# Attention value products in four 32-column tiles instead of two 64-column tiles, on 8 cores

**Profiler page.** How to read it: one execution, slowest core, us unless ns; L and a number is a source line. 1 busy time by engine, 2 the same in 40 slices (tenths; PEclk the granted TensorE clock), 3 DMA queues, 4 the chain that set the end, 5 groups by cost and what they waited for, 6 DMA issues and landing times.

```text
span 3229.0 us, 66951 instructions; the slowest of 8 cores (3220.6 to 3229.0 us)
## 1 busy us (share of the span) xinstructions
PE 3100.6 (96%) x23805; PEld 1275.3 (39%) x23805; DVE 2099.8 (65%) x2517; ACT 1860.5 (58%) x2762; POOL 291.5 (9%) x265
## 2 busy tenths in 40 slices
PE   4999949999999999999999999999899999999998
PEld 2444423333333333333333333333344444444444
DVE  5655447777877877877877788777563544444353
ACT  3466518888888888888888866676431222222121
POOL 3111100000000000000000034000100000000000
PEclk8999969999999999999999999999999999999999
DMA  5599631131131121221122120031121000010100
GB/s 158 178 281 278 201 111 41 43 89 56 48 99 45 52 91 47 73 73 58 57 73 73 47 64 12 8 99 34 50 69 40 20 32 28 21 40 21 40 8 20
DMA packets 77089, 232.35 MB, mean 72 GB/s; under 512 B 35040, under 2 KB 35168, under 8 KB 71136
## 3 DMA queue, kind: packets, MB, share of 16 engines
q1 hardware_dynamic: 63328, 181.92, 19.0%
q0 software_dynamic: 13440, 46.15, 4.1%
HBM read 181.50 MB, written 46.27 MB: 71 GB/s over the span
## 4 chain that ended last, share of the span: by engine, by line
PE 93%; DVE 2%; ACT 2%; DMA 1%; issue 1%; SPq 0%; DVEq 0%; ACTq 0%; POOL 0%; POOLq 0%
PE av L544 23%; PE ps L532 22%; PE ph L478 10%; PE psm L566 9%; PE pf_g L628 7%; PE pf_u L636 7%; PE pf_d L661 7%; PE pf_d L595 4%; PE pm L504 2%; ACT f_gT L782 1%; DVE wlo L914 1%; PE pm L510 1%; DMA msks<-msk 1%; PE pth L457 0%; PE ptl L460 0%
## 5 line engine op out<-in xcount | busy, mean ns | idle before, releaser
L914 DVE TENSOR_TENSOR wlo<-w 128x1024 bf16<-128x1024 f32 x1024 | 1266.8, 1275 | 394.5 <-ACT w L725 390.9
L725 ACT ACTIVATE w<-ps,cb 128x512 f32<-128x512 f32 x2048 | 1239.5, 688 | 404.9 <-PE ps L532 395.2
L532 PE MATMUL ps<-qq,hb 64*128 64x512 bf16 x6144 | 755.6, 379 | 2.1 <-ACT w L725 1.5
L544 PE MATMUL av<-w,vv 128*64 128x512 bf16 x4096 | 565.3, 396 | 0.0
L532 PEld LDWEIGHTS ps<-qq,hb 64*128 64x128 bf16 x6144 | 258.6, 94 | 451.4 <-issue 204.0
L769 ACT ACTIVATE f_sg<-pf_g,f_sc 128x512 f32<-128x512 f32 x128 | 87.9, 687 | 598.5 <-PE pf_g L628 598.3
L566 PE MATMUL psm<-w,onesb 128*32 128x512 bf16 x2048 | 328.1, 399 | 0.0
L544 PE MATMUL av<-wlo,vv 128*64 128x512 bf16 x2048 | 312.0, 378 | 8.0 <-DVE wlo L914 7.6
L544 PEld LDWEIGHTS av<-w,vv 128*64 128x64 bf16 x4096 | 185.6, 108 | 339.2 <-issue 217.9
L566 PE MATMUL psm<-wlo,onesb 128*32 128x512 bf16 x2048 | 314.0, 385 | 0.0
L628 PE MATMUL pf_g<-f_wg,f_xT 128*128 128x512 fp8e4 x1024 | 243.6, 381 | 1.4 <-ACT f_xT L758 1.4
(11 more groups left out here) (119 smaller groups left out, 2525.2 us busy)
## 6 DMA issues: line engine op xcount, KB each, us to landing
raw<-wgT SPq DMA_DIRECT2D x16, 2048.0 KB, 11.0
raw<-wuT SPq DMA_DIRECT2D x16, 2048.0 KB, 11.0
raw<-wdT SPq DMA_DIRECT2D x16, 2048.0 KB, 11.2
xa<-x_full SPq DMA_DIRECT2D x32, 512.0 KB, 12.3
h_d<-hst POOLq DMA_DIRECT2D x64, 256.0 KB, 8.2
hb<-h_d SPq DMA_DIRECT2D x8, 2048.0 KB, 10.8
rbc<-rc_d SPq DMA_DIRECT2D x64, 128.0 KB, 4.8
at_d<-ahl POOLq DMA_DIRECT2D x32, 256.0 KB, 2.8
```

Of the source, the lines that this page charges most:

```text
L532: mm = te.matmul(ps[2 * (it % 2) + hx][:], h[64 * hx:64 * hx + 64, hl, rc * 128:(rc + 1) * 128], q[64 * hx:64 * hx + 64, ql, sc * 512:(sc ...
L544: te.matmul(av[n % 2][64 * hx:64 * hx + 64, :], v[:, vl, rc, 64 * hx:64 * hx + 64], w[hx], start=(first and rc == 0), stop=(last and rc == ...
L725: ac.activation(w32[:, it % 4, 512 * hx:512 * (hx + 1)], ps[2 * (it % 2) + hx][:], AFT.Exp, bias=cb[:, p % 2, 2 * sc + hx:2 * sc + hx + 1] ...
L914: v.tensor_tensor(wlo[:, k, :], w32[:, k, :], w16[:, k, 1::2], ALU.subtract).then_inc(v_wl, 1)
```

**Timings so far.**

| what | before |
|---|---|
| median of three runs | 3230.49 us (3229.13 to 3231.26) |
| the profiled execution's own time | 3230.51 us |
| its span, slowest core | 3229.0 us |
| PE busy | 3100.6 us, 96% |
| DVE busy | 2099.8 us, 65% |
| ACT busy | 1860.5 us, 58% |
| chain that ended last: PE's share | 93% |
| of it `ps` L532, `av` L544, `psm` L566 | 22%, 23%, 9% |

**Computes.**

```python
h = jnp.einsum('bse,end->bsnd', x, proj_weight)
q = jnp.einsum('bsnd,ndh->bsnh', h, attn_weight)
scores = jnp.einsum('bsnh,brnh->bsnr', q, h) / head_dim
w = jax.nn.softmax(scores, axis=-1)
v = jnp.einsum('brnd,ndh->brnh', h, value_weight)
attn_out = jnp.einsum('bsnr,brnh->bsnh', w, v)
...
x = x + _L0_attn_ref(_layernorm(x, axis=-1), ...)
x = x + _L0_ffn_ref(_layernorm(x, axis=-1), ...)
```

**Patch.** Each value product is issued as four matmuls of 32 weight columns at four column positions, where it was two of 64 columns at two positions. Tiles 0 and 1 stream the first head's weights, tiles 2 and 3 the second's. The bytes written, the order of the passes and the waits stay as they were.

```diff
         def value(it, w, vl, first=False, last=False):
             n, rc, v = it // 32, it % 32, vv[(it // 128) % 2]
-            for hx in range(2):
-                te.matmul(av[n % 2][64 * hx:64 * hx + 64, :], v[:, vl, rc, 64 * hx:64 * hx + 64],
-                          w[hx], start=(first and rc == 0), stop=(last and rc == 31),
-                          tile_position=(0, 64 * hx))
+
+            for g in range(4):
+                te.matmul(av[n % 2][32 * g:32 * g + 32, :], v[:, vl, rc, 32 * g:32 * g + 32],
+                          w[g // 2], start=(first and rc == 0), stop=(last and rc == 31),
+                          tile_position=(0, 32 * g))
```

**Predicted.** TensorE was taken to bound the attention. Removing a tile-form change saves 31 to 51 us, added matmuls and loads cost 15 us: net 16 to 36, taken as 33, giving 3197 us, range 3165 to 3250.

**Outcome.** Change in run time: -1.7%.

The kernel after took 3175.11 and 3178.17 us against 3230.49 us before: ratio 0.9833, 95% interval 0.9812 to 0.9854, 1.7% faster. Executions in which the granted clock of a die fell are left out of all comparisons, and the one experiment whose profile has such a die is read on a core of the other.

The account below looks back on a forecast made before the run.

Parts of the forecast that it names:

- TensorE sets the pace, and a step of it saved is saved in the end: In the attention, TensorE has 93% of the chain of waits and batches follow without pause, so savings lie on the path.
- The change of form costs 0.06 to 0.10 us, 31 to 51 us in all: Between value products and sums, one change of tile form removed per batch saves 0.06 to 0.10 us, 31 to 51 us.
- Groups of four cost 5 ns more than pairs, 15 us in all: Six groups per batch, each of four narrow matmuls, step 5 ns slower than a pair, adding 15 us over 512 batches.
- The sum, 33 us saved, 3197 us: Whole kernel: net 16 to 36 us saved; 33 us taken since later loads also begin earlier, giving 3197 us.
- The way to the other side, four strided streams at once and many short instructions: Upper-half groups cost 18 ns more each, all six groups 15 ns: 83 us less 41, near 3257 us; slower chance 0.27.

**Why the prediction was right, and which term was mis-sized.**

The main cause: the change makes the value products and the sums one tile form (rows by columns of a tile), so that TensorE no longer changes form between them, and each change of form costs about 0.10 us on the engine that sets the pace. It happened 512 times, which makes 51 us of the saving. The kernel went from 3230.5 to 3175.1 and 3178.2 us. In each batch the value products run over the upper halves of `w`, then over the low halves `wlo`, and then come the sums. All four combinations of the two widths were measured (the two kernels with wide sums leave out the sums over the low halves, in as many groups of 512 elements):

| value tiles | sum tiles | time, us | low-half products to the sums, us |
|---|---|---|---|
| 64 columns (before) | 32 columns | 3229.1 to 3231.3 | 0.53 |
| 32 columns (after) | 32 columns | 3175.1, 3178.2 | 0.43 |
| 64 columns | 64 columns | 3171.1 to 3173.3 | 0.43 |
| 32 columns | 64 columns | 3226.8 to 3230.5 | 0.55 |

With 960 changes of form put into the old kernel by reordering alone it took 3326.6 us, 0.100 us for each; with that order in the new kernel, where no form changes, 3172.2 to 3174.4.

- **TensorE sets the pace, and a step of it saved is saved in the end.** Right. TensorE had 93% of the chain of waits before, was busy 59.7 us less afterwards, and the span fell by 55.4 us.
- **The change of form costs 0.06 to 0.10 us, 31 to 51 us in all.** Right, at the upper end. The time from the low-half products to the sums fell from 0.53 to 0.43 us; 512 x 0.10 = 51 us. The sign in the trace was the weight loads: within a form they run about 0.22 us ahead of their matmuls, at a change of form they start with them.
- **Groups of four cost 5 ns more than pairs, 15 us in all.** This is the term that was mis-sized, and its sign was wrong. The step of 0.24 us that it rests on came from two groups of sums, the first of which stood right behind a change of form, and 5 ns is less than time stamps of 0.01 us can tell. In the new kernel the four upper-half groups take 0.92 us where the pairs took 0.94, with narrow sums behind them and with wide ones: about 0.02 us less in each batch, some 10 us in all, instead of 15 us more. The two low-half groups take 0.43 us up to the sums, as two pairs do beside wide sums. Why the narrow groups step a little faster was not tested.
- **The sum, 33 us saved, 3197 us.** The direction and the mechanism were right, and the time lies inside the stated range of 3165 to 3250, which is wide. The saving was about 54 us (3230.5 less the mean of 3175.1 and 3178.2): the 15 us were charged for nothing, and the change of form stood at the upper end of its term. The reason given for taking 33 out of 16 to 36, that later loads also begin earlier, added nothing visible: the sums up to the scores take 0.57 us before and after.
- **The way to the other side, four strided streams at once and many short instructions.** It did not occur. An upper-half matmul lasted 393 ns with four streams and 396 with two, and 16 matmuls took 0.92 us where 8 had taken 0.94. Its sum also had a slip: 83 us less the 41 of the switch leaves 42, which ends near 3272 us and not 3257.
- **Not foreseen: a part is given back.** An undisturbed batch became 3.44 - 3.32 = 0.12 us shorter, which would be some 61 us over 512 batches. The attention, read by the start of the last sum, ended 2314.2 - 2262.4 = 51.8 us earlier. TensorE's wait for VectorE's remainders `wlo` grew from 7.6 us in 12 waits to 13.7 us in 33, which is 6.1 of the nearly 10 us between the two. Most of the rest lies in the upper-half groups: over all batches of the two traces their median went from 942 to 915 ns, 27 less, but their mean from 945 to 925, 20 less, and 7 ns times 512 are 3.6 us. What delays some of them was not tested.

The waits of TensorE in the attention, by the view of who waited for whom, one kernel to a fence, before and after (engine, line, waited for: us in total, times, longest):

```profile
PE av L544 <- DVE wlo L914: 7.6, 12, 2.6
```

```profile
PE av L545 <- DVE wlo L915: 13.7, 33, 2.8
```

What stays open is what the 0.10 us consists of: a load that no longer hides (95 ns for 32 columns, about as long as the loss), or the array emptying before the new form. The step was 0.53 us where sums of 32 columns had to be loaded and 0.55 where it was 64, whose load lasts 108 ns. That would fit the load, but one such pair does not decide it, and no run parted the two.

**What to carry to other kernels.**

Where TensorE is the bound, count the changes of tile form (rows by columns of a tile) per round, not the matmuls: here each cost about 0.10 us, a little under half of the 0.23 us of a group of 512 elements. Give neighbouring stages one form, even if one of them then needs twice the instructions; that was free here, where the tiles of a group ran side by side (16 narrow matmuls took 0.92 us, 8 wide ones 0.94). The trace names the places: weight loads that start together with their matmul after an idle stretch, though nothing is being waited for. The two changes that are left in each batch, to the scores and back, have the same sign.

**What the runs showed of the hardware that was not expected.**

- Doubling the value matmuls from 6,144 to 12,288 cost no time by itself. With one form for products and sums the kernel took 3175.1 and 3178.2 us with the narrow ones and 3171.1 to 3173.3 with the wide ones; with two forms 3226.8 to 3230.5 and 3229.1 to 3231.3.
- Loads ran ahead of running matmuls that use the same rows of the array: all value tiles have the full 128 rows, and the loads of the low-half products began at 1506.29 us, before their first matmul at 1506.52, while the matmuls of the upper halves were recorded as running. The Trainium skill, "TensorE: Matmul & The Clock Gate", Part 3 (Packing small matmuls), The mechanism, states in its list of what overlaps that a load overlaps running matmuls only where the row group differs. That does not hold here. The same section also names the background weight buffer as a place that a load is pulled ahead into, which would fit; no run here shows where the loads went.
- A change of form cost nearly the same in either direction. The step from value products to sums took 0.31 us with a change of form and 0.21 without one, the step from sums to value products 0.34 and 0.23, so 0.10 and 0.11 us (the same order of instructions in the old and in the new kernel).
